# Two of four table fields for GpSimd's adds, and run-time checks in place of a clamp on VectorE, in an attention and mixture-of-experts kernel

**Profiler page.** The page is one execution under the profiler, slowest core; times in us unless marked ns, Lnnn a source line. Parts: engine busy times, 40 slices in busy tenths (PEclk is TensorE's granted clock), DMA queues, the critical chain, the costliest instruction groups (busy, mean ns, idle before and its releaser), DMA issues.

```text
span 1101.8 us, 29788 instructions
## 1 busy us (share of the span) xinstructions
PE 1001.7 (91%) x7192; PEld 480.2 (44%) x7193; DVE 715.3 (65%) x1360; ACT 772.9 (70%) x1798; POOL 735.2 (67%) x657
## 2 busy tenths in 40 slices
PE   6589999999999999882399999999999999999996
PEld 2122222222222222221266666666666666666663
DVE  6878899999999987876554554554554554554521
ACT  2178888888888887771277667777677676777674
POOL 3023477777777774446567777877777777787775
PEclk8599999999999998996699999999999999999999
DMA  6423444444444433320488889888789898888674
GB/s 213 132 73 108 127 128 128 128 126 129 119 127 130 120 107 96 103 92 21 124 245 207 204 227 228 211 213 230 193 211 234 210 223 213 207 211 226 119 143 89
DMA packets 88882, 175.58 MB, mean 159 GB/s; under 512 B 23658, under 2 KB 40426, under 8 KB 84594
## 3 DMA queue, kind: packets, MB, share of 16 engines
q0 software_dynamic: 38080, 75.58, 31.9%
q1 hardware_dynamic: 50736, 99.26, 28.2%
q10 hardware_dynamic: 4, 0.02, 0.0%
HBM read 118.30 MB, written 61.58 MB: 163 GB/s over the span
## 4 chain that ended last, share of the span: by engine, by line
PE 39%; issue 4%; DVEq 3%; DMA 2%; DVE 2%; ACT 1%; ACTq 1%; POOL 0%; POOLq 0%; SPq 0%
PE ps L1757 21%; PE ps L1765 5%; PE ps L1783 2%; PE ps L1786 2%; PE ps L1784 2%; PE ps L1787 2%; PE ps L1785 2%; DVEq L364 2%; DMA out<-v,s_idx 1%; DVE w_lo L1401 1%; PE ps L1773 1%; PE ps L1775 1%; PE ps L1774 1%; DVE w_hi L1396 1%; ACTq L364 1%
## 5 line engine op out<-in xcount | busy, mean ns | idle before, releaser
L1055 DVE TENSOR_REDUCE mx<-ps 128x2 f32<-128x1024 f32 x256 | 303.7, 1222 | 35.5 <-PE ps L1729 32.5
L1757 PE MATMUL ps<-w_hi,o_raw 128*128 x1200 | 318.0, 327 | 0.0
L789 ACT ACTIVATE pr<-ps 128x512 f32<-128x512 f32 x512 | 278.8, 602 | 49.0 <-PE ps L1706 48.0
L763 POOL DMA_INDIRECT out<-v,s_idx x148 | 250.3, 1691 | 86.5 <-ACT g_idx L779 40.2
L742 POOL DMA_INDIRECT pr<-normalised_tokens,g_idx x155 | 170.5, 1100 | 58.2 <-issue 21.9
L1757 PE MATMUL ps<-w_lo,o_raw 128*128 x600 | 196.2, 327 | 0.0
L779 ACT ACTIVATE o_raw<-ps 128x1024 f16<-128x1024 f16 (+1 forms) x183 | 174.9, 956 | 1.6 <-PE ps L1765 1.1
L1413 DVE SCALAR_TENSOR_TENSOR rope_b<-rope_a,stacks,ps 128x192 f32<-128x192 f32 x150 | 61.4, 410 | 146.8 <-ACT rope_a L942 107.4
L615 POOL DMA_INDIRECT expert_rows<-rows,rowi x128 | 128.8, 1006 | 41.1 <-issue 40.6
L1757 PEld LDWEIGHTS ps<-w_hi,o_raw 128*128 128x128 f16 x1200 | 117.7, 98 | 85.8 <-issue 1.0
L1718 PE MATMUL ps<-pr,v 128*32 128x512 f32 x1024 | 138.3, 612 | 0.9 <-ACT pr L789 0.6
(11 more groups left out here) (165 smaller groups left out, 1446.3 us busy)
## 6 DMA issues: line engine op xcount, KB each, us to landing
stage<-in_expert_w SPq DMA_DIRECT2D x32, 1280.0 KB
stacks<-qk_parts SPq DMA_DIRECT2D x128, 96.0 KB, 2.7
w_lo<-in_x SPq DMA_DIRECT2D x32, 256.0 KB, 2.9
w_lo<-in_ctx SPq DMA_DIRECT2D x32, 256.0 KB, 5.7
qk_parts<-qk SPq DMA_DIRECT2D x32, 256.0 KB
qk_parts<-qk SPq DMA_DIRECT2D x32, 128.0 KB
out<-x SPq DMA_DIRECT2D x16, 256.0 KB, 4.5
normalised_tokens<-x2s SPq DMA_DIRECT2D x16, 256.0 KB, 2.5
```

Source lines behind the costliest of these rows:

```text
L763: nc.gpsimd.indirect_dma_start(out_rows, bass.IndirectOffsetOnAxis(s_idx[:, s.slot(4), 0:1], 0), y_sb[:, s.slot(4), :], None, bounds_check ...
L789: nc.scalar.activation(pr[:, n % 8, :], bank(f"s{n}"), ACT.Exp, scale=DH ** -0.5).then_inc(exp_done, 1)
L1055: V.tensor_reduce(mx[:, b.slot(2), at:at + 3:2, tile], bank(f"m{n}"), AXX, ALU.max).then_inc(mx_done, 1)
L1757: last = mm(ps[:, s.slot(2), 0:2 * INTER], xt[:, s.slot(2), at:at + P], w[:, cols], start=(m == 0), stop=(m == 3 * KT - 1))
```

**Timings so far.**

| | us |
|---|---|
| median of 3 runs | 1099.05 |
| lowest and highest | 1098.71, 1103.6 |
| the profiled execution, its time | 1103.6 |
| the profiled execution, its span | 1101.8 |
| PE busy over the span | 1001.7 (91%) |
| DVE busy | 715.3 (65%) |
| ACT busy | 772.9 (70%) |
| POOL busy | 735.2 (67%) |

**Task.**

```python
# x, ctx: (16, 128, 512) f32; one cross attention (8 heads of 16 channels), then a mixture of experts
x = x + xattn(layernorm(x), ctx)         # per batch, channels 128, length 512
h = layernorm(x).reshape(-1, 512)        # 2048 tokens of 512
logits = h @ gate_w.T                    # 32 experts
sel_w, sel_e = top_k(logits, 8); sel_w = softmax(sel_w)
g = einsum('th,eih->tei', h, w_gate_proj)   # inner size 192
u = einsum('th,eih->tei', h, w_up_proj)
hh = silu(g) * u * masked_w[:, :, None]     # zero where an expert was not chosen
x = x + einsum('tei,ehi->th', hh, w_down_proj)
```

**Patch.** On GpSimd, `add` loads two fields of its table instead of four, those of the semaphores that the two steps before it use, and waits for these; on the third semaphore it waits for the add three steps back without a table, and the fourth is the add's own, which ScalarE's `rows_to_add` and `read_y` have waited for. On VectorE, the `SPLIT` fields are loaded with `waited=True`, which checks each loaded value against its bounds at run time, and the clamp of the value at zero through the register `split_now` is gone.

```diff
--- before.py
+++ after.py
@@ -744,7 +744,7 @@
             for d in range(AHEAD - LEAD):
                 gather(Turn(0, d, GROUP, STEPS))
 
-            at_least_none = [gp.alloc_register(f"adds_before{n}") for n in range(4)]
+            at_least_none = [gp.alloc_register(f"adds_before{n}") for n in range(2)]
 
             def add(s):
                 if not s.live():
@@ -752,13 +752,16 @@
 
                 if isinstance(s.k, int) and s.count(1) == 0:
                     gp.wait_ge(before_in, 16)
-                before = fields(gp, s, 0, 4, 16 * (STEPS // 4 + 1), table=before_tab, width=4)
+                one, two = (s + -1).slot(4), (s + -2).slot(4)
+                first = min(one, two)
+                before = fields(gp, s, first, 2, 16 * (STEPS // 4 + 1), abs(one - two), table=before_tab, width=4)
                 for held, v in zip(at_least_none, before):
                     gp.reg_alu(held, v, 0, ALU.max)
                 gp.wait_ge(s_set, s.count(1, 1))
                 gp.wait_ge(y_out, s.count(1, 1))
-                for q in range(4):
-                    gp.wait_ge(added[q], at_least_none[q])
+                need(gp, added[(s + -3).slot(4)], (s + -3).rounds(4, 16, 32))
+                for q, adds in zip(sorted((one, two)), at_least_none):
+                    gp.wait_ge(added[q], adds)
                 apart(gp)
                 nc.gpsimd.indirect_dma_start(out_rows, bass.IndirectOffsetOnAxis(s_idx[:, s.slot(4), 0:1], 0), y_sb[:, s.slot(4), :], None,
                                              bounds_check=TOKENS - 1, oob_is_err=False, compute_op=ALU.add).then_inc(added[s.slot(4)], 16)
@@ -1379,15 +1382,11 @@
 
             HI_PIECE, LO_PIECE = WCOLS // 2, WCOLS // 5
 
-            split_now = dve.alloc_register("split_now")
-
             def next_weights(split, between):
 
 
                 with dve.If(split > 0):
-                    dve.reg_alu(split_now, split, 0, ALU.max)
-                    now = dve.snap(split_now, min_val=0, max_val=(E - 1) * FREED + STEPS + 1)
-                    nxt, freed = now // FREED, now % FREED
+                    nxt, freed = split // FREED, split % FREED
                     slot, src = (nxt % SLOTS) * WCOLS, (nxt % 2) * WCOLS
                     at_slot, at_src = dve.snap(slot, max_val=(SLOTS - 1) * WCOLS), dve.snap(src, max_val=WCOLS)
                     dve.wait_ge(w_in, nxt * 16 + 16)
@@ -1426,7 +1425,7 @@
                 if (s + 1).live():
                     low_of_h(s + 1)
                 if ahead.live() and (first == 0 or not splits):
-                    for n, flag in enumerate(fields(dve, ahead, SPLIT, 4 - first, (E - 1) * FREED + STEPS + 1, STEP_FIELDS)):
+                    for n, flag in enumerate(fields(dve, ahead, SPLIT, 4 - first, (E - 1) * FREED + STEPS + 1, STEP_FIELDS, waited=True)):
                         splits[first + n] = flag
                 if (s + 2).live() and (first == 0 or not places):
                     for n, place_at in enumerate(fields(dve, s + 2, ROW, 4 - first, LAST_PLACE, STEP_FIELDS)):
```

**Effect.** New time over old: 1.0112, so slower.

| | us |
|---|---|
| the changed kernel, median of 4 runs | 1113.65 (1111.24 to 1115.43) |
| the kernel before, median of 4 runs | 1100.85 (1098.71 to 1103.6) |
| ratio, 95% interval | 1.0112 (1.0082 to 1.0143) |
| the profiled execution, its time and span | 1112.54, 1110.8 |

The change costs 12.8 us in the medians, and by the interval between 9 and 16 us. The profiled executions lie 8.9 us apart: that of the kernel before is the slowest of its four runs.

What follows compares the result with a forecast made beforehand. The prediction took TensorE to set the pace in the expert stage, with VectorE's work on the path at group heads with a split. GpSimd 0 and late heads 4 us gave 1099 + 4 = 1103 us, range 1096.5 to 1108.5.

Steps and rivals of the forecast that it cites:

- TensorE sets the pace, and its waits are for VectorE: Expert stage, 541 to 1093 us: TensorE busy 548.86 of 552.00 us; its one named wait, for VectorE, 8 times, 2.3 us.
- GpSimd's part is worth nothing: GpSimd's adds in the expert stage lie off the path: share 0, in the tail at most a few tenths.
- The path: VectorE's queue where a four-step group begins with a weight split: groups already late (15.05 against 14.57 us), added time reaches TensorE whole.
- The price of the checks: VectorE, group head: four run-time checks cost up to 1.05 us, net up to 0.84 us without the 0.21 us clamp.
- Eight late heads: Group heads with a split in the expert stage: eight give up to 6.7 us; with overlap and slack, 4 us taken.
- The range: Whole kernel: 1103.0 us predicted, between 1096.5 and 1108.5 us.
- The way to the other side: Late heads: checks overlap loads, removed clamp and registers save 0.3 to 0.6 us each; kernel near 1095 us; faster: 0.06.

**Why the prediction was wrong.**

The main cause of the loss is the time that the four run-time checks add in VectorE's queue at the head of a group of four steps, where the group begins with a weight split. With the checks added there and nothing else changed the kernel lost 11.1 us (ratio 1.0106, 1.0076 to 1.0136); with the checks in, the clamp out and GpSimd untouched it lost 8.3 us (1.0069, 1.0046 to 1.0093). With four checks behind the second step of the group it lost nothing that can be measured (1.0008, 0.9986 to 1.0031): in 21 of the 37 groups VectorE still waited some 1.2 us or more for ScalarE behind them. Those were of a shorter form, which cost 6.6 us when it was added at the head to the four checks there. With one check per split in place of four per group nothing was lost either (0.9999, 0.998 to 1.0019).

- **TensorE sets the pace, and its waits are for VectorE.** Right in the main. Within the stage it waited for VectorE's hidden values and their f16 parts 8 times and 2.3 us before, and 12 times and 6.5 us in the changed kernel. It also waited once, for 0.8 us, behind its own table load.
- **GpSimd's part is worth nothing.** Right: done alone, 0.9997 (0.9982 to 1.0011). TensorE did not wait for an add.
- **The path.** Right. Delay at a group's head that begins with a split reaches TensorE. In the profile of the changed kernel almost all of the 6.4 us by which the expert stage grew are in steps behind such heads.
- **The price of the checks.** About right, and a little over what was said: up to 1.05 us for four was said, and 1.13 us was measured at one head. The removed clamp was counted at its full 0.21 us, but other register work stands in its place and only 0.10 us came back. The table load behind the checks got 0.66 us shorter, so of a net price of at most 0.84 us that was said, 0.37 us was left at that head.
- **Eight late heads, of which "4 us" was taken as the whole loss.** This is the step that failed: the sum priced only the heads at which TensorE had waited before, and put everything else at nothing. Those heads came out about as sized, though the 4 us were a guess between nothing and 6.7 us. Nine steps behind a head were late by more than 0.2 us before, and in the three profiles with four checks at the head (the whole change, VectorE's half, the checks alone) they were later by 3.6, 2.8 and 4.0 us in all. What the sum left out is another 2.8 us in the changed kernel, 4.6 us with VectorE's half alone and 5.0 us with the checks alone. In the changed kernel 1.1 us of it are two heads that had just met their time and now missed it, 1.4 us are the steps that follow a late one, which were late by 1.1 us in all before and by 2.5 us now, and 0.3 us is a step that waited for gathered rows.
- **Why the step behind a late one is late too.** This was not in the sum. Behind the late step TensorE's sequencer takes up its next table load late, and TensorE stands still until the load has ended: at 803.54 us for 0.79 us, behind a load from 801.88 to 803.29 us. In the kernel before, the load of the same step took 0.52 us, from 795.88 us on, and TensorE did not wait behind it. The four profiles with the checks at the head (that of the kernel which checks each value twice is the fourth) show 16 such waits before the transposes of gathered rows, and each ends 0.25 to 0.30 us behind the end of such a load.
- **The range.** Its top, 1108.5 us, was 9.5 us above the median of 1099.05 us that it started from. That median was low: with a fourth run it was 1100.85 us, and beside the experiments the kernel before ran at 1102.9 and 1103.9 us. The loss was 12.8 us in the first comparison. The profiled executions, 8.9 us apart, show 6.4 us of it in the expert stage and 2.3 us in the attention, where the granted clock fell to 0.58 for some microseconds; an execution with GpSimd's half alone had the same fall (0.55) at an unchanged time of the kernel, and against that execution the stage is 8.1 us longer. VectorE's half alone costs 5.1 to 10.3 us by its interval, the whole change 9.0 to 15.7 us. Whether the two halves together cost more than VectorE's alone isn't settled; between the profiles the stage differs by only 1.0 us, and the other way.
- **The way to the other side**, that the clamp's loss would shorten the late heads, had at most a small part: with the checks in place, the kernel without the clamp was 2.8 us faster than with it by the medians, but the intervals overlap (1.0046 to 1.0093 and 1.0076 to 1.0136). The checks outweigh it.

The dose was steeper than the time spent in the queue. With a second, shorter check of each value, 0.54 us more of checks at a head cost the kernel 6.6 us more. Against VectorE's half alone, TensorE's waits for the hidden values themselves went from 2 times and 0.5 us to 5 times and 2.2 us, and its waits behind its own table loads from 4 times and 1.9 us to 9 times and 3.4 us.

The Trainium skill, in "Advanced Engine Details and Errata", section "Sequencer Loop", has an engine's sequencer read instructions one after the other, push engine instructions into a queue and execute control instructions itself. The trace agrees as far as it goes: the split, which takes its addresses from registers, began at 613.58 us, behind the sequencer's checks and loads from 609.46 us on, while VectorE itself did nothing for 3.82 us.

**What to carry to other kernels.**

An engine that is half idle can still be late at one place, and register work of its sequencer is paid for there: look in the chain of waits for the sequencer's lines, and price a change by the places at which the pacing engine waits or nearly waits, not only by those where it waited before. Where a value has to be checked or bounded, do it once where the value is used, or in a step with slack; instructions of the same kind cost 6.6 us at the head of the group and nothing behind its second step. When a delay is added to a chain that is late already, expect more late places, and behind them waits of another kind, as the pacing engine's own sequencer falls behind with its loads.

**What the runs showed of the hardware that was not expected.**

Loading half the fields took longer. GpSimd's load from the table of adds, first with four fields side by side (the kernel before), then with two, one or three apart (GpSimd's half alone):

```profile
L364 POOLq TENSOR_LOAD <-before_tab x148: 322/330/1037, 554.2 to 1093.1; - x148
```

```profile
L364 POOLq TENSOR_LOAD <-before_tab x148: 507/522/1312, 556.8 to 1094.2; - x148
```

The median went from 330 to 522 ns, and it costs the kernel nothing. The Trainium skill, in "Runtime: NRT & Kernel Launch", section "Instruction fetch mechanics", gives about 200 ns per register for such loads, there from HBM. These are loads from on-chip memory, and here two registers took longer than four. What makes the difference (alignment, distance or the count itself) wasn't tried.

A check that comes with a load took 183 + 23 ns by the medians, one on a value that is already in a register 43 + 23 ns.

A table load got shorter as the checks ahead of it grew: 1.83 us without, 1.17 us behind four checks, at heads of the same kind. What it waits for meanwhile is not shown. TensorE's own table loads took from 0.30 to 1.41 us in the changed kernel, 0.57 us by the median, and the longest is the one behind which TensorE stood still for 0.79 us.
